# Transposes of a finished sequence one product later, and attention operations at other places of five hand-written orders

## The chip, the cores and the metric

One core of a Trainium2 chip runs the whole block in one launch. The metric is the device time of the launch in microseconds; the median of three runs of the kernel before is 1027.97 us (1027.09 to 1028.59). Its engines are TensorE (PE; weight loads are shown apart as PEld), VectorE (DVE), ScalarE (ACT), GpSimd (POOL) and SyncE (SP), which here only issues DMAs. Each runs its own list of instructions in order and waits on semaphores.

## What is computed

Sixteen sequences of 512 tokens with 128 features pass an attention block and a feed-forward block, each between two layer norms and with a residual:

```python
x = x + _layernorm(_L0_attn_ref(_layernorm(x), W_q, b_q, W_k, b_k, W_v, b_v, W_o, b_o, rel_k_table, rel_v_table))
x = x + _layernorm(_L0_ffn_ref(_layernorm(x), router_w, router_bias, sw1, sw3, sw2, ew1, ew2))
```

The attention has 16 heads of 8 features, a causal mask, and a learned term for the distance between query and key, clipped to -2..2, in the scores and in the values:

```python
scores = jnp.einsum('bhqd,bhkd->bhqk', Qh, Kh)
scores = (scores + jnp.einsum('bhqd,qkd->bhqk', Qh, rel_k)) / scale
scores = jnp.where(causal[None, None], scores, -1e9)
attn = jax.nn.softmax(scores, axis=-1)
out = jnp.einsum('bhqk,bhkd->bhqd', attn, Vh) + jnp.einsum('bhqk,qkd->bhqd', attn, rel_v)
```

The feed-forward block adds a shared part, `silu(xf @ sw1) * (xf @ sw3) @ sw2`, and eight experts with a gelu, of which a token takes the two with the highest sigmoid scores, weighted by these.

## The kernel before

**Attention.** It runs as 19 steps, t = 0 to 18 (class `Step`). In a step four sequences are in work at different stages: F (sequence t: first norm, queries and keys), A (t-1: scores and their row maxima, values), B (t-2: exponentials, causal mask, probabilities times values) and C (t-3: the last part of these, output projection, norm, residual, second norm, router logits). In the first and last steps some stages are empty: step 17 has no F and no A.

A full step has 20 rounds (four groups of five). In each round PE writes two units of scores s (L1520, and their masks, L1541), of which DVE takes the row maximum (L1129), and two units e of scores transposed (L1498), of which ACT takes the exponential (L800) and POOL clears the masked part (L642); both have three banks of PSUM in rotation. PE then multiplies probabilities with values (L1558). The dictionary `AT` names the round in which every other use of a PSUM bank stands on PE:

- `xT` and `xn2`: the transposes of the normalised rows (L1566) of stages F and C
- `m1`, `m0`: transposes of the row maxima of either half of the heads, which ACT copies to `mT` (L885) and SP sends on by DMA into the stacked queries `qs` (L471), behind the key stacks (L457)
- `av0` to `av3`: transposes of the results of group 0 to 3, which DVE then divides and writes to `o_tok` (L1177 to L1189); `oT` (L1566) and `oproj` (L1606): transposes and output projection of these
- `q`, `k`, `v0`, `s_tok`, `e_sums`, `logits`: the projections, the scores of the two neighbouring positions, sums of exponentials, and the router

The order of each engine's list around these is written by hand: on DVE `maxima(lo, hi)` does row maxima lo to hi-1, on ACT `exps(lo, hi)` the exponentials, on POOL `masks(lo, hi)` the masks, and a call between two of these has its place there. The norms are done by DVE (`ln1_bn`, `y_bn`, `x1_bn`: BN_STATS, L1087; `aggregate`: BN_AGGR, L1092) and POOL (`normalise`: variance L621, subtraction, power and product to L626; the sum of residual and y, L702). `max_half` (L1151 to L1158) forms the maximum m of a half of the heads and the differences d of the near scores to it, of which ACT takes the exponential (`p_near_exp`, L892). In step 17 DVE also does the routing: `gates_scores` and `gates_second` find a token's best and second-best expert, `gates_shares` their weights.

**Feed-forward.** Then follow the 16 sequences with ten units each (`UNITS`: two of the shared part, eight of the experts). For each unit PE does the first products (`first`, three matmuls for an expert, six for the shared part, L1675), ACT the activation (L1002, L1006), DVE the hidden rows (L1437, L1438, L1442), ACT and POOL split them in a high part (L990) and a low part (L722), and PE does the second products (`second`, three matmuls, L1710) five units later (`LAG`). At the end of a sequence ACT copies its sum (fT, L983), PE transposes it (`end_transpose`, L1718), DVE takes its statistics (L1368, L1371), POOL the variance and the power (L734, L738), DVE scales it (L1381) and POOL adds the residual (L744).

## Time and profile before

| | |
|---|---|
| median of three runs | 1027.97 us |
| profiled execution | 1024.06 us, of which the span of the instructions is 1022.3 us |
| busy: PE, DVE, POOL, ACT, PEld | 886.1, 840.7, 728.1, 672.2, 515.8 us |
| DMA | 74.93 MB, mean 73 GB/s |
| attention steps | until 740 us, a full step 41.43 us |
| feed-forward stage | 740 to 1022 us, a sequence 15.9 us |

The rows are of that one execution; times count from its first instruction. In a row of the timeline stand the start, how long the engine was on it, the engine, the line, the operation with what it writes and reads, how many such instructions in a row, and in brackets how long the engine stood idle before and what it is thought to have waited for. Instructions of one engine can overlap by some hundredths, so a start counts for more than an end.

### The profile page before, as it was taken

The page shows a single profiled execution, that of the slowest core. Times are in us where ns is not written, and L with a number is a line of the kernel's source. Part 1 is how long each engine was busy: PE and PEld are TensorE (multiplying, and loading weights), DVE is VectorE, ACT ScalarE, POOL GpSimd, SP SyncE. Part 2 cuts the span into 40 slices and gives each one's busy share as a digit, 9 for nine tenths or more (in the row PEclk, how much of TensorE's full clock was granted, in tenths as well). Part 3 has the DMA queues.
Part 4 walks back from the last instruction along what each step waited for, and adds up shares of the span by engine and source line. Part 5 has one row for each costly group of instructions (what it writes and reads, how often), then busy time and mean ns, then how long its engine had stood idle before and what let it go on. Part 6 is the DMA issues. An engine that isn't in the chain of part 4 may idle for free. (4 is left out here: it accounts for less than half of the span.)

```text
span 1022.3 us, 23461 instructions
## 1 busy us (share of the span) xinstructions
PE 886.1 (87%) x7655; PEld 515.8 (50%) x7655; DVE 840.7 (82%) x1948; ACT 672.2 (66%) x1305; POOL 728.1 (71%) x940
## 2 busy tenths in 40 slices
PE   2778889889889899898988988987668999999995
PEld 0324444444444444444444444432257888787784
DVE  5578888888988888888888898888558888888884
ACT  2038677777676776767777767666256767767674
POOL 4135686866867768678686686665367898998987
PEclk9959999999999999999999999999879999999998
DMA  2710110111101101011010110102314555546541
GB/s 49 172 44 33 36 45 32 48 34 41 47 32 45 42 33 51 29 44 45 31 48 33 42 48 30 45 20 57 122 63 135 178 158 176 163 146 181 158 165 31
DMA packets 64004, 74.93 MB, mean 73 GB/s; under 512 B 10032, under 2 KB 39600, under 8 KB 63904
## 3 DMA queue, kind: packets, MB, share of 16 engines
q1 hardware_dynamic: 61536, 73.17, 22.5%
q8 instruction: 56, 0.92, 0.4%
q10 hardware_dynamic: 2368, 0.48, 0.3%
q14 instruction: 44, 0.36, 0.1%
HBM read 43.75 MB, written 8.65 MB: 51 GB/s over the span
## 5 line engine op out<-in xcount | busy, mean ns | idle before, releaser
L1129 DVE TENSOR_REDUCE mx<-ps_s 128x1 f32<-128x512 f32 (+2 forms) x640 | 409.4, 682 | 82.8 <-PE ps_s L1541 82.3
L800 ACT ACTIVATE prob<-ps_e 128x512 f32<-128x512 f32 x640 | 349.5, 606 | 101.6 <-PE ps_e L1498 101.4
L642 POOL TENSOR_SCALAR_AFFINE_SELECT prob<-prob 128x516 f32<-128x516 f32 (+1 forms) x320 | 174.8, 571 | 139.6 <-ACT prob L800 139.6
L1520 PE MATMUL ps_s<-ks,qs 63*128 63x512 f16 (+3 forms) x1024 | 224.7, 312 | 47.0 <-DVE mx L1129 31.9
L1498 PE MATMUL ps_e<-qs,ks 64*128 64x512 f16 (+3 forms) x1024 | 210.6, 304 | 3.7 <-ACT prob L800 1.7
L722 POOL TENSOR_TENSOR hidden_low<-hidden,hidden_high 128x512 fp32r<-128x512 f32 x144 | 189.8, 1341 | 22.3 <-ACT hidden_high L990 21.0
L1558 PE MATMUL ps_av<-prob,vp 128*32 128x512 f32 (+3 forms) x2048 | 181.5, 450 | 4.3 <-POOL prob L642 4.2
L1520 PEld LDWEIGHTS ps_s<-ks,qs 63*128 63x128 f16 x1024 | 67.2, 95 | 183.6 <-DVE mx L1129 82.1
L990 ACT CAST hidden_high<-hidden 128x512 fp32r<-128x512 f32 x160 | 98.5, 615 | 60.5 <-DVE hidden L1438 27.0
L1541 PE MATMUL ps_s<-masked_at,below_r 64*128 64x128 bf16 (+3 forms) x640 | 103.6, 211 | 0.0
L1541 PE MATMUL ps_s<-masked_at,below 64*128 64x130 bf16 (+3 forms) x640 | 91.8, 213 | 0.0
L1498 PEld LDWEIGHTS ps_e<-qs,ks 64*128 64x128 f16 x1024 | 67.9, 94 | 29.9 <-ACT prob L800 18.5
L1442 DVE TENSOR_TENSOR hidden<-gate_rows,ps_e 128x512 f32<-128x512 f32 x96 | 62.9, 680 | 13.7 <-ACT ps_e L1006 13.4
L1558 PEld LDWEIGHTS ps_av<-prob,vp 128*32 128x32 f32 x2048 | 47.3, 109 | 52.5 <-issue 27.3
L1541 PEld LDWEIGHTS ps_s<-masked_at,below_r 64*128 64x128 bf16 x640 | 59.9, 97 | 18.3 <-issue 2.0
L1006 ACT ACTIVATE ps_e<-ps_e 128x512 f32<-128x512 f32 x96 | 55.8, 581 | 8.0 <-PE ps_e L1675 8.0
L1541 PEld LDWEIGHTS ps_s<-masked_at,below 64*128 64x128 bf16 x640 | 53.1, 97 | 13.4 <-issue 2.2
L672 POOL TENSOR_TENSOR v_near<-v_near,p 128x256 f32<-128x256 f32 x64 | 39.1, 632 | 18.8 <-ACT p L892 12.4
L624 POOL TENSOR_TENSOR rs<-var,neg_half 128x4 f32<-128x4 f32 x48 | 48.9, 1020 | 3.8
L621 POOL TENSOR_SCALAR var<-mv 128x4 f32<-128x4 f32 x48 | 10.1, 210 | 53.2 <-DVE mv L1092 50.9
L1566 PEld LDWEIGHTS ps_misc<-ident,av_s 128*128 128x128 f32 x256 | 27.7, 144 | 32.5 <-issue 29.3
L1566 PE MATMUL ps_misc<-ident,av_s 128*128 128x128 f32 x256 | 43.1, 292 | 1.0 <-ACT av_s L865 1.0
(188 smaller groups left out, 1857.2 us busy)
## 6 DMA issues: line engine op xcount, KB each, us to landing
gate_rows<-gates_dram SPq DMA_DIRECT2D x128, 256.0 KB, 3.6
qs<-qh SPq DMA_DIRECT2D x128, 32.0 KB
qs<-ql SPq DMA_DIRECT2D x128, 32.0 KB
xnT_dram<-oT SPq DMA_DIRECT2D x16, 256.0 KB, 2.0
xeT<-xnT_dram SPq DMA_DIRECT2D x16, 256.0 KB, 2.7
out<-result SPq DMA_DIRECT2D x16, 256.0 KB, 2.3
v_near<-v_back SPq DMA_DIRECT2D x16, 254.0 KB
ks<-kh SPq DMA_DIRECT2D x124, 32.0 KB
```

The costliest lines, as they stand in the source:

```text
L642: pool.affine_select(out=v, in_=v, compare_op=ALU.is_ge, fill=0.0, base=-2, pattern=cols, channel_multiplier=-1).then_inc(S["p_masked"], 1)
L722: pool.tensor_tensor(hidden_low[hid(f, i)][:, :].bitcast(F32R), hidden[hid(f, i)][:, :], hidden_high[hid(f, i)][:, :], ALU.subtract).then_ ...
L800: act.activation(prob[g % 2][:, u, b, :], ps_e[bank][:, :], ACT.Exp, scale=SCALE).then_inc(S["e_done"], 1)
L990: act.copy(hidden_high[hid(f, i)][:, :].bitcast(F32R), hidden[hid(f, i)][:, :]).then_inc(S["high_ready"], 1)
L1006: act.activation(front[k % 4][:, :], front[k % 4][:, :], ACT.Gelu).then_inc(S["act_ready"], 1)
L1129: dve.tensor_reduce(out, src, AX.X, ALU.max).then_inc(s_free[bank], 1)
L1442: dve.tensor_tensor(hidden[hid(f, i)][:, :], gate_rows[:, k, :], front[k % 4][:, :], ALU.mult).then_inc(S["hidden_ready"], 1)
L1498: last = pe.matmul(scores[:, at:at + WIDTH[kt]], ks[par][rows, pr, P * kt:P * kt + P], qs[par][rows, pr, P * kt:SEQ], start=True, stop=True)
L1520: pe.matmul(scores[:, at:at + P * (qt + 1)], qs[par][rows, 2 * g + off, P * qt:P * qt + P], ks[par][rows, 2 * g + off, 0:P * (qt + 1)], st ...
L1541: last = pe.matmul(diagonals(both[b], u, part), (below if b == part else below_r)[rows, :], columns, start=False, stop=(part == 1))
L1558: last = pe.matmul(ps_av[32 * j:32 * j + 32, P * kt:SEQ], vp[par][:, kt, 4 * g + j, :], prob[g % 2][:, u, j % 2, at:at + w], start=(kt == ...
L1566: last = pe.transpose(dst(i), src(i), unit)
```

## The change

The dictionary of rounds and the lists of POOL, ACT, DVE and PE are changed; no operation is added or removed, and no shape, buffer or queue. The diff, cut to the lines that the text speaks of:

```diff
-AT = {"e_sums": 1, "av2": 2, "m1": 4, "v0": 5, "av3": 6, "xT": 6, "s_tok": 7, "oT": 7, "q": 9,
-      "k": 10, "oproj": 11, "av0": 14, "m0": 15, "av1": 17, "xn2": 18, "logits": 19}
+AT = {"e_sums": 1, "av2": 2, "m1": 4, "v0": 5, "av3": 6, "xT": 6, "oT": 7, "q": 9, "s_tok": 10, "k": 10,
+      "oproj": 11, "av0": 11, "m0": 16, "av1": 17, "xn2": 18, "logits": 19}
```

POOL's list:

```diff
-                masks(0, 3)
+                masks(0, 2)
                 if st.F:
                     normalise(st, st.f, xn[:, :, :], tiles(xr[:, st.seq(st.f), :]), mv1, var1, rs1,
                               "stats1").then_inc(S["xn_ready"], 1)
-                masks(3, 10)
+                masks(2, 10)
                 if st.F:
                     split(st)
-                masks(10, 12)
                 if st.C:
                     own.mark(normalise(st, st.c, y[:, :, :], y[:, :, :], mv2, var2, rs2, "stats2"))
...
-                masks(12, 15)
+                masks(10, 14)
                 if st.C:
                     normalise(st, st.c, xn2[:, :, :], tiles(xr[:, st.c, :]), mv3, var3, rs3,
                               "stats3").then_inc(S["xn2_ready"], 1)
-                masks(15, 16)
+                masks(14, 16)
```

ACT's list:

```diff
-                exps(2, 3)
                 if st.B:
                     p_near_exp(st, st.b, 1)
-                exps(3, 7)
+                exps(2, 6)
                 if st.B:
                     mT_out(st, st.b, 1)
-                exps(7, 9)
+                exps(6, 9)
...
+                exps(33, 34)
                 if st.A:
                     mT_out(st, st.a, 0)
-                exps(32, 35)
```

DVE's list:

```diff
-                if st.F:
-                    ln1_bn(st)
                 maxima(0, 2)
...
-                maxima(3, 7)
+                maxima(3, 6)
+                if st.F:
+                    ln1_bn(st)
+                maxima(6, 7)
                 if st.F:
                     aggregate(st1, mv1, "stats1")
...
                 maxima(10, 11)
+                if st.t0 == NSEQ + 1:
+                    gates_second(0, EARLY)
+                maxima(11, 12)
...
-                maxima(11, 13)
-                if st.t0 == NSEQ + 1:
-                    gates_second(0, EARLY)
-                maxima(13, 18)
+                maxima(12, 19)
                 if st.A:
                     s_tok_out(st)
...
                 if st.C:
                     x1_bn(st)
-                maxima(30, 32)
+                maxima(30, 31)
                 if st.C:
                     aggregate(st3, mv3, "stats3")
-                maxima(32, 36)
+                maxima(31, 34)
                 if st.B:
                     av_tok_out(st, st.b, 1)
```

PE, feed-forward stage:

```diff
+                    if i == LAG + 1 and f.s0 > 0:
+                        end_transpose(f, -1)
+
                     if i >= LAG or f.s0 > 0:
                         second(f, i - LAG)
-                    if i == LAG and f.s0 > 0:
-                        end_transpose(f, -1)
```

Further moves on ACT, not shown: the key differences kd stand two exponentials earlier and one later, the copies of av1 and xn2 one unit later or earlier, the copy of m0 (`mT_out(st, st.a, 0)`) two exponentials later, as AT's round 16 wants.

The last part of a steady step on DVE and the head of the next: maxima of scores (mx), statistics and aggregate of x1 (BN_STATS and BN_AGGR, the first pair), and the statistics of the new sequence. Before:

```order
L1087 BN_STATS st<-xr 128x6 x4
L1129 TENSOR_REDUCE mx<-ps_s 128x1 x2
L1092 BN_AGGR mv<-st 128x2 x4
L1129 TENSOR_REDUCE mx<-ps_s 128x4 x2
L1129 TENSOR_REDUCE mx<-ps_s 128x2 x2
L1177 TENSOR_TENSOR den<-ps_misc,p_near 128x4x4
...
L1129 TENSOR_REDUCE mx<-ps_s 128x4 x2
L1087 BN_STATS st<-xr 128x6 x4
L1129 TENSOR_REDUCE mx<-ps_s 128x1 x2
L1151 TENSOR_REDUCE mx<-mx 128x8
```

And after (line numbers of DVE are three lower):

```order
L1084 BN_STATS st<-xr 128x6 x4
L1126 TENSOR_REDUCE mx<-ps_s 128x1
L1089 BN_AGGR mv<-st 128x2 x4
L1126 TENSOR_REDUCE mx<-ps_s 128x1
L1126 TENSOR_REDUCE mx<-ps_s 128x4 x2
...
L1126 TENSOR_REDUCE mx<-ps_s 128x4 x2
L1126 TENSOR_REDUCE mx<-ps_s 128x1 x2
L1148 TENSOR_REDUCE mx<-mx 128x8
...
L1126 TENSOR_REDUCE mx<-ps_s 128x2 x2
L1084 BN_STATS st<-xr 128x6 x4
L1126 TENSOR_REDUCE mx<-ps_s 128x1
L1089 BN_AGGR mv<-st 128x2 x4
```

One of the two maxima between statistics and aggregate of x1 has moved behind the aggregate, and the statistics of the new sequence from the step's first maxima to the last maximum ahead of their aggregate.

DVE in step 17, from the end of the best experts' choice: den, num, rden and o_tok are the tokens of group 3, sel to one (L1260 to L1263 before) the second choice, y the output projection. Before:

```order
L1245 TENSOR_TENSOR one<-one,best 128x448
L1177 TENSOR_TENSOR den<-ps_misc,p_near 128x4x4
L1179 TENSOR_TENSOR num<-ps_misc,near 128x4x32
L1184 RECIPROCAL rden<-den 128x32
L1189 TENSOR_TENSOR o_tok<-num,rden 128x4x64
L1260 SCALAR_TENSOR_TENSOR sel<-one,sel 128x448
...
L1263 TENSOR_TENSOR one<-one 128x448
L1197 TENSOR_TENSOR y<-ps_s,bo 128x512
```

After:

```order
L1242 TENSOR_TENSOR one<-one,best 128x448
L1257 SCALAR_TENSOR_TENSOR sel<-one,sel 128x448
...
L1260 TENSOR_TENSOR one<-one 128x448
L1174 TENSOR_TENSOR den<-ps_misc,p_near 128x4x4
L1176 TENSOR_TENSOR num<-ps_misc,near 128x4x32
L1181 RECIPROCAL rden<-den 128x32
L1186 TENSOR_TENSOR o_tok<-num,rden 128x4x64
L1194 TENSOR_TENSOR y<-ps_s,bo 128x512
```

The seven operations of the second choice have moved from behind the tokens to ahead of them.

PE at the end of a sequence in the feed-forward stage: second products into ps_av, transposes of fT, first products into ps_e. Before:

```order
L1710 MATMUL ps_av<-hidden_low,w_high 128x512
L1716 REGISTER_ALU
L1718 MATMUL ps_misc<-ident,fT 128x128 x4
L214 REGISTER_ALU
L1675 MATMUL ps_e<-xe_high,w_high 128x512
L1675 MATMUL ps_e<-xe_low,w_high 128x512
L1675 MATMUL ps_e<-xe_high,w_low 128x512
L1698 REGISTER_ALU
L1710 MATMUL ps_av<-hidden_high,w_high 128x512
```

After (line numbers of PE are six lower):

```order
L1704 MATMUL ps_av<-hidden_low,w_high 128x512
L214 REGISTER_ALU
L1669 MATMUL ps_e<-xe_high,w_high 128x512
L1669 MATMUL ps_e<-xe_low,w_high 128x512
L1669 MATMUL ps_e<-xe_high,w_low 128x512
L1710 REGISTER_ALU
L1712 MATMUL ps_misc<-ident,fT 128x128 x4
L1692 REGISTER_ALU
L1704 MATMUL ps_av<-hidden_high,w_high 128x512
```

The transposes have moved behind the three first products that followed them.

## Rows read from the trace of the kernel before

**Rows 1.** Windows: busy time by engine in three stretches, clock, DMA share, GB/s

```profile
core 0: us, PE busy (x) PEld busy (x) DVE busy (x) ACT busy (x) POOL busy (x), PEclk, DMA share, GB/s
274.10:315.53 41.43, 37.36 (x412) 18.74 (x409) 36.06 (x91) 30.06 (x61) 30.65 (x45) 1.00 0.12 40
686.60:727.00 40.40, 30.11 (x234) 11.62 (x234) 26.48 (x58) 24.24 (x50) 25.05 (x37) 0.87 0.16 43
913.92:929.82 15.90, 15.51 (x71) 12.53 (x70) 13.87 (x28) 11.28 (x22) 14.44 (x13) 1.00 0.52 164
```

**Rows 2.** Waits of the whole run: us in total, times, longest us

```profile
DVE mx L1129 <- PE ps_s L1541: 82.3, 123, 7.9
PEld ps_s L1520 <- DVE mx L1129: 82.1, 145, 2.2
```

**Rows 3.** Timeline, DVE, head of a steady step

```profile
274.17 0.86 DVE L1087 BATCH_NORM_STATS2 st<-xr 128x6 f32<-128x128 f32 x4
274.95 1.27 DVE L1129 TENSOR_REDUCE mx<-ps_s 128x1 f32<-128x512 f32 x2
...
280.79 0.69 DVE L1129 TENSOR_REDUCE mx<-ps_s 128x1 f32<-128x512 f32 x1 [0.34 <-PE ps_s L1541]
281.40 0.37 DVE L1092 BATCH_NORM_AGGREGATE mv<-st 128x2 f32<-128x6 f32 x4
```

**Rows 4.** Timeline, ACT, same step: exponential 6 and the copy of m1

```profile
280.52 0.60 ACT L800 ACTIVATE prob<-ps_e 128x512 f32<-128x512 f32 x1 [0.99 <-PE ps_e L1498]
281.11 0.58 ACT L885 COPY mT<-ps_misc 8x512 f16<-8x512 f16 x1
```

**Rows 5.** Line 1158 in the whole run: ns min/median/max, first and last start

```profile
L1158 DVE SCALAR_TENSOR_TENSOR d<-m,s_tok x64: 177/194/1077, 55.0 to 687.6; 128x32 f32<-128x32 f16 x64
```

**Rows 6.** Timeline, POOL then PE, same step: normalised xn and its transposes

```profile
284.47 1.04 POOL L626 TENSOR_TENSOR xn<-xn,rs 128x512 f32<-128x512 f32 x1
...
285.65 0.63 PE L1566 MATMUL ps_e<-ident,xn 128*128 128x128 f32 x4 [0.91 <-ACT prob L800]
```

**Rows 7.** Timeline, tail of the same step: DVE, POOL, PE, SP

```profile
305.12 0.86 DVE L1087 BATCH_NORM_STATS2 st<-xr 128x6 f32<-128x128 f32 x4
...
307.09 0.38 DVE L1092 BATCH_NORM_AGGREGATE mv<-st 128x2 f32<-128x6 f32 x4
...
304.78 1.64 POOL L642 TENSOR_SCALAR_AFFINE_SELECT prob<-prob 128x516 f32<-128x516 f32 x3
307.66 0.20 POOL L621 TENSOR_SCALAR var<-mv 128x4 f32<-128x4 f32 x1 [1.24 <-DVE mv L1092]
...
311.35 0.63 PE L1566 MATMUL ps_misc<-ident,y 128*128 128x128 f32 x4 [0.75 <-POOL y L626]
...
310.89 1.24 SPq L471 DMA_DIRECT2D qs<-mT  x2
```

**Rows 8.** Timeline, step 17: DVE, PE, POOL

```profile
700.16 0.62 DVE L1260 SCALAR_TENSOR_TENSOR sel<-one,sel 128x448 f32<-128x448 f32 x1
...
707.70 0.69 DVE L1197 TENSOR_TENSOR y<-ps_s,bo 128x512 f32<-128x512 f32 x1 [2.76 <-PE ps_s L1606]
...
717.13 0.86 DVE L1087 BATCH_NORM_STATS2 st<-xr 128x6 f32<-128x128 f32 x4
...
700.38 0.93 PE L1566 MATMUL ps_e<-ident,o_tok 128*128 128x128 f32 x4 [2.92 <-DVE o_tok L1189]
...
718.72 0.19 POOL L621 TENSOR_SCALAR var<-mv 128x4 f32<-128x4 f32 x1 [0.35 <-DVE mv L1092]
```

**Rows 9.** Timeline, end of a feed-forward sequence: DVE, then PE

```profile
913.92 1.37 DVE L1381 TENSOR_SCALAR y<-ps_av,mv,rs 128x128 f32<-128x128 f32 x4 [0.34 <-POOL rs L738]
...
925.55 0.88 DVE L1368 BATCH_NORM_STATS2 st<-ps_misc 128x6 f32<-128x128 f32 x4
...
929.82 1.05 DVE L1381 TENSOR_SCALAR y<-ps_misc,mv,rs 128x128 f32<-128x128 f32 x3 [0.33 <-POOL rs L738]
...
921.82 0.66 PE L1718 MATMUL ps_misc<-ident,fT 128*128 128x128 f32 x4 [0.39 <-ACT fT L983]
```

More of the change, by code:

```diff
@@ L949, in step @@
                     k_out(st)
[L950 removed]
+                exps(20, 22)
                 if st.F:
                     kd_out(st, 0)
[L953 to L954 removed]
+                exps(22, 32)
                 if st.F:
                     kd_out(st, 1)
[L957 removed]
                 if st.B:
                     av_out(st, st.b, 1)
[L960 removed]
+                exps(32, 33)
+                if st.t0 == NSEQ + 2:
+                    ffn_part(Ffn(0), 0, FIRST)
+                exps(33, 34)
                 if st.A:
                     mT_out(st, st.a, 0)
[L963 removed]
+                exps(34, 35)
+                if st.C:
+                    xn2T_out(st)
+                exps(35, 36)
                 if st.A:
                     p_near_exp(st, st.a, 0)
[L966 to L970 removed]
+                exps(36, 39)
                 if st.C:
                     logits_out(st)
[L973 removed]
+                exps(39, 40)
                 if st.B:
                     av_out(st, st.b, 2)
[L976 removed]
                 if st.t0 == 0:
@@ L1302, in step @@
                     gates_scores(0, EARLY)
-                maxima(3, 7)
+                maxima(3, 6)
+                if st.F:
+                    ln1_bn(st)
+                maxima(6, 7)
                 if st.F:
                     aggregate(st1, mv1, "stats1")
-                maxima(7, 9)
-                maxima(9, 10)
+                maxima(7, 10)
                 if st.A:
@@ L1319, in step @@
                     split_rows_low(Ffn(0), 0)
-                maxima(11, 13)
-                if st.t0 == NSEQ + 1:
-                    gates_second(0, EARLY)
-                maxima(13, 18)
+                maxima(12, 19)
                 if st.A:
                     s_tok_out(st)
-                maxima(18, 22)
+                maxima(19, 22)
                 if st.C:
@@ L1332, in step @@
                     aggregate(st2, mv2, "stats2")
-                maxima(23, 24)
+                maxima(23, 25)
                 if st.A:
                     max_half(st, st.a, 0)
-                maxima(24, 25)
                 if st.t0 == NSEQ + 1:
                     gates_shares(0, EARLY)
-                maxima(25, 28)
                 if st.B:
                     av_tok_out(st, st.b, 0)
-                maxima(28, 30)
+                maxima(25, 30)
                 if st.t0 == NSEQ + 2:
@@ L1346, in step @@
                     x1_bn(st)
-                maxima(30, 32)
+                maxima(30, 31)
                 if st.C:
                     aggregate(st3, mv3, "stats3")
-                maxima(32, 36)
+                maxima(31, 34)
                 if st.B:
                     av_tok_out(st, st.b, 1)
-                maxima(36, 40)
+                maxima(34, 40)
                 own.end()
```

12 lines of the change are left out of this document (removed).

## The prediction

> **What bounds the kernel now.** I read the windows first [rows 1]. A full attention step is 41.43 us long and no engine fills it: PE is busy for 37.36 us, DVE for 36.06, ACT and POOL for some 30. In the window of a finished feed-forward sequence PE is busy for 15.51 of 15.90 us. So the attention steps are not bound by the throughput of an engine, and the list of waits tells why [rows 2]: DVE's row maxima wait for PE's scores (82.3 us in 123 waits), and PE's scores wait for DVE's maxima (82.1 us in 145). With three banks of scores the two take turns, and whatever either does in between its units delays the other.
>
> So I followed one steady step (274.10 to 315.53) by its chain. At its head DVE does the four norm statistics of the new sequence (274.17), then the first maxima, and comes to maximum 6 at 280.79 and to the aggregate at 281.40 [rows 3]. GpSimd normalises from that, ending 285.51, and PE's transposes of xn start at 285.65 after .91 us of waiting; the row names ACT, but the last thing to arrive is POOL's xn, .14 us before [rows 6]. At the tail, statistics of x1 start on DVE at 305.12 and the aggregate at 307.09, with two maxima between; POOL, which had waited 1.24 us for that aggregate, normalises from 307.66, and PE's transposes of it start at 311.35 after .75 us of waiting [rows 7]. The logits, the last two scores and the next step's head follow that. This chain ends each step, and it is the same in the 13 steps 3 to 15; steps 2 and 16, where a part of the work is missing, share about half of it each, so I count 14 steps.
>
> **The change, part by part.** The listing of the order shows each move where the diff puts it, so "it does not do what it says" needs no chance.
>
> *The statistics leave the step's head.* Before, they stand between the last maximum of one step and the first of the next and take .78 us of issue (274.17 to 274.95) [rows 3]. After, they stand behind maximum 5, before maximum 6. The aggregate behind maximum 6 has the same work ahead of it, so it gains only what DVE waited there, .34 us [rows 3], for scores that PE now writes earlier. I take .37 (six maxima and the half maximum end .78 earlier, the statistics then cost .78, and the .34 us wait is gone with .03 of issue). What reaches the tail is less, since DVE and PE wait for each other in between. ACT takes some back: the copy of m1 to SBUF stood behind exponential 6 (280.52, then the copy at 281.11) and now stands ahead of it [rows 4]. The copy needs PE's transposes of m1, so exponential 6 ends one copy later (.58 us), and PE's unit 9, which needs its bank, with it. I carry half of the .37, .19 us, to the statistics of x1; the bounds are 0.37 (all of it) and -.58 (the whole copy passes on, and nothing of the gain).
>
> *The aggregate of x1 comes one maximum earlier.* From 305.12 to 307.09 are .78 of statistics and two maxima of .60; one of these goes behind. That is .60 us for POOL, if POOL is free: it had waited 1.24 us, but now does four masks after x1's addition instead of three, and one mask is 1.64/3 = .55 [rows 7]. So POOL can start 1.24 - .55 = .69 us earlier, plus what x1 itself gains. DVE's side is .60 + .19 = .79. The smaller of the two, .69 to .79, decides; I take **.70 per step**. PE had .75 us of waiting there [rows 7], so it can take all of that. Bounds: 1.24 - .55 + .37 = 1.05 above; .60 - .58, nearly 0, below.
>
> *The other moves* (s_tok, av0, m0, av1, keys, exponentials of p) I cost at nothing. Each stands at another round beside work that waits anyway, and the sets of DVE operations ahead of x1's statistics are the same. The cover of m0 is SP's queue: the DMAs of mT go out at 310.89 [rows 7], after the key stacks that SP issues one by one ahead of them, so ACT's copy, two exponentials (1.2 us) later, is not the last to come. If that cover went, a late mT would hold back the next step's first exponentials by up to .6 us.
> One cost is open. The DVE operation that forms the differences d from two inputs lasts from 177 ns to 1077 ns, 194 in the median [rows 5], and max_half, to which it belongs, now meets other work of POOL. The Trainium skill ("SBUF — State Buffer", Who interferes with whom) says that a DVE instruction with two SBUF inputs contends with a GpSimd instruction that reads SBUF. By it the steady step could gain or lose as much as that row's spread; the sum by it would be the same with .9 us a step to either side, which the row cannot place.
>
> *Step 17* has no new sequence and no scores, and there DVE does the routing instead. The second choice of experts (seven operations from 700.16 to 707.70 - 2.76 = 704.94, so 4.78 us [rows 8]) stood behind the tokens of attention part 3 and now stands ahead of them. These tokens are on the path: PE waited 2.92 us for o_tok and started at 700.38, DVE waited 2.76 us for the output projection until 707.70, statistics of x1 started at 717.13, and POOL waited .35 us for their aggregate until 718.72 [rows 8]. Before, the seven operations filled the time in which DVE would have idled for the projection. After, that idle time is longer and the seven are ahead of it. DVE does the rest (y, its statistics, the shares, the tokens of part 0, x1) in the same order, so all of it comes 4.78 us later. Queued behind them on DVE are the tokens, and PE with its exponential units waits for these. I take **+4.8 us**; bounds 3.5 (a part of the following waits was for work that is not delayed) and 5.5 (one mask more behind x1's addition becomes the last).
>
> *The transposes of the feed-forward stage.* PE waited for ACT's copy of fT, .39 us at 921.82 [rows 9]. Moved behind the next three products, that wait goes. But DVE's scaling of the finished sequence starts at 913.92 and at 929.82, 15.90 us apart [rows 9], and I can follow that whole period without PE: scale, silu and the gated hidden rows on DVE, the hidden_high copy and the gelu on ACT, statistics on DVE, the power on POOL, for which the scale waits .34 and .33 us. PE runs 15.51 busy in it. So I take **0**: PE's wait moves to the second products behind. The transposes come three products later, but DVE's statistics that read them start at 925.55, 3.1 us after the transposes end now (921.82 + .66) [rows 9]. Bounds: -5.5 us (rival B), and +1 if the statistics become late after all.
>
> The sum against the profiled run of 1024.06 us: 14 x .70 = 9.8 less, 4.8 more, 0 in the last stage, so 5.0 us less, 1019.1. That run lies 3.9 us under the median of the timed runs (1027.97); I take the same difference there, **1022.97, say 1023.0 us**.
>
> **The rivals.**
> *A, the forecast*: 1023.0, own range 1018.5 to 1027 (per step .45 to 1.0, step 17 from 3.5 to 5.5).
> *B, the feed-forward stage is bound by PE.* PE is 15.51 of 15.90 us busy [rows 1]. If its idle time counts, 14 sequences gain .39 each, 5.5 us: 1023.0 - 5.5 = 1017.5. For it: the busy share. Against it: the chain without PE that adds up to 15.90. The Trainium skill ("Perfetto Trace Analysis", Identifying the Most-Contended Engine) says to improve the engine of the highest occupancy first, which speaks for B, but also that busy matmuls of TensorE say little, which speaks against it; PEld is at 12.53 here [rows 1].
> *C, slower.* The copy of m1 ahead of exponential 6 makes PE's unit 9 late in each step by .58, and the score behind it on PE and DVE's maximum with it. Then the .60 of the aggregate is given back, the steady gain is 0, and step 17 stands alone: 1027.97 + 4.8 = 1032.8. It decides as soon as a step gains less than 4.8/14 = .34 us. For it: DVE and PE wait for each other in most rounds [rows 2]. Against it: ACT has 11 us of slack in a step, and waited .99 us for PE ahead of that very exponential [rows 4].
> *D, step 17 is hidden.* If PE is held up there by ACT's exponentials and not by o_tok, the 4.8 us are free: 1023.0 - 4.8 = 1018.2. The 2.92 us that PE waited for o_tok speak against it.
> *E, the whole gain of the head lasts.* 1.05 us per step: 14 x 1.05 - 4.8 = 9.9 less, 1018.1.
>
> **How the numbers follow.** A .47, B .08, C .18, D .11, E .16. The range must leave out no more than 2 in 10: down to 1014.5 it takes in B, D and E with some of their spread, up to 1030.5 all of A and a third of C. About 0.2% (2.1 us) is what a measurement of this kernel can tell from no change: faster is below 1025.9, slower above 1030.0. Of A .43 is faster and .04 the same; B, D and E are faster (.35); of C .13 is slower and .05 the same. Faster .78, same .09, slower .13.
>
> **What would show it.** In a steady step of the changed kernel: a period of about 40.7 us instead of 41.43; the aggregate of x1 1.4 us behind its statistics instead of 2.0; PE's wait for y at the transposes of xn2 about as before or gone. If A is right, step 17 is about 45.2 us long instead of 40.40 and PE's wait for o_tok there is some 7.7 us. In the last stage DVE's scales still come 15.9 us apart, and PE's wait stands at a second product. Wrong would be: PE waiting for ACT's exponential 6 or POOL waiting for masks ahead of xn2 in each step (C); scales 15.5 us apart (B); a step 17 of 40 to 41 us (D).

## The result and the profile after

The changed kernel takes 1015.51 us (median of four runs, 1014.53 to 1016.83) against 1027.53 us before (four runs, 1026.19 to 1028.59): the ratio is 0.9889, with a 95% interval of 0.9874 to 0.9904. That is 12.0 us less, where 5.0 were forecast. The time lies inside the range, but the gain is 2.4 times the forecast one.

The windows of the changed kernel, of the same steady step, of step 17 and of one feed-forward sequence, with the same columns as [rows 1]:

```profile
core 0: us, PE busy (x) PEld busy (x) DVE busy (x) ACT busy (x) POOL busy (x), PEclk, DMA share, GB/s
271.80:312.11 40.31, 36.50 (x411) 18.40 (x412) 35.29 (x91) 30.25 (x62) 30.57 (x46) 1.00 0.12 41
674.18:718.28 44.10, 29.13 (x234) 11.40 (x232) 25.65 (x59) 23.41 (x48) 25.08 (x37) 0.84 0.14 39
905.93:921.84 15.91, 15.72 (x71) 12.56 (x70) 13.87 (x27) 11.16 (x22) 14.45 (x13) 1.00 0.54 167
```

The steady step is 40.31 us long, 1.12 less than before, where .70 was forecast. A feed-forward sequence is as long as it was, although PE now is busy in .21 us more of it. Step 17 has become 4.3 us longer, as foreseen. Its window in [rows 1] ends .5 us later than the step; between the same events as here (from ACT's first exponential of the step to that of the next) it was 39.82 us long before:

```profile
686.65:726.47 39.82, 30.11 (x234) 11.62 (x234) 26.45 (x58) 23.66 (x49) 25.05 (x37) 0.87 0.16 43
```

The tail of a steady step, from POOL's norm of y on, in the changed kernel (POOL, then DVE, then PE); the rows of before are [rows 7]:

```profile
296.87 0.19 POOL L621 TENSOR_SCALAR var<-mv 128x4 f32<-128x4 f32 x1 [0.59 <-DVE mv L1089]
...
300.53 1.27 POOL L701 TENSOR_TENSOR xr<-xr,y 128x512 f32<-128x512 f32 x1
301.76 2.24 POOL L642 TENSOR_SCALAR_AFFINE_SELECT prob<-prob 128x516 f32<-128x516 f32 x4
304.08 0.19 POOL L621 TENSOR_SCALAR var<-mv 128x4 f32<-128x4 f32 x1
...
301.83 0.87 DVE L1084 BATCH_NORM_STATS2 st<-xr 128x6 f32<-128x128 f32 x4
...
303.21 0.37 DVE L1089 BATCH_NORM_AGGREGATE mv<-st 128x2 f32<-128x6 f32 x4
...
307.87 0.63 PE L1560 MATMUL ps_misc<-ident,y 128*128 128x128 f32 x4 [0.29 <-POOL y L626]
```

Counted from the step's first exponential (274.33 before, 271.80 after), the statistics of x1 on DVE start at 30.03 us instead of 30.79, the aggregate at 31.41 instead of 32.76, POOL's variance for xn2 at 32.28 instead of 33.33, and PE's transposes of xn2 at 36.07 instead of 37.02. POOL's wait of 1.24 us for that aggregate is gone: it now comes from its fourth mask straight to the variance. So POOL has become the last at this place, as the forecast said it might, but from an earlier x1.

Where x1's earlier start comes from is seen in DVE's half maximum. Before, with POOL's rows beside it (DVE, then POOL):

```profile
298.87 0.37 DVE L1092 BATCH_NORM_AGGREGATE mv<-st 128x2 f32<-128x6 f32 x4
...
300.18 1.14 DVE L1158 SCALAR_TENSOR_TENSOR d<-m,s_tok 128x32 f32<-128x32 f16 x2
...
298.79 1.03 POOL L642 TENSOR_SCALAR_AFFINE_SELECT prob<-prob 128x516 f32<-128x516 f32 x2
299.91 0.20 POOL L621 TENSOR_SCALAR var<-mv 128x4 f32<-128x4 f32 x1
300.19 1.09 POOL L622 TENSOR_TENSOR y<-y,mv 128x512 f32<-128x512 f32 x1
```

After:

```profile
297.96 0.27 DVE L1151 SCALAR_TENSOR_TENSOR m<-mx,s_best 128x32 f16<-128x32 f32 x1
298.26 0.29 DVE L1155 SCALAR_TENSOR_TENSOR d<-m,s_tok 128x32 f32<-128x32 f16 x2
...
297.14 1.04 POOL L622 TENSOR_TENSOR y<-y,mv 128x512 f32<-128x512 f32 x1
298.26 1.07 POOL L624 TENSOR_TENSOR rs<-var,neg_half 128x4 f32<-128x4 f32 x1
```

Two things stood there that the forecast left out of its sum. POOL had the aggregate of y at 299.24 (298.87 + .37) but did masks 10 and 11 until 299.82 first. And DVE's two operations that form d lasted 1.14 us, until POOL's subtraction ended (301.32 and 301.28). After the change m, the operation ahead of d, meets only the end of the subtraction (they end at 298.23 and 298.18) and lasts .27; d meets POOL's power and lasts .29.

**The execution that the forecast was summed on.** The first profiled run of the kernel before (1024.06 us) lay 3.5 us under its median. A second profiled execution of the same kernel (1026.91 us, below as before_again) shows a place where executions differ: not a steady step, which is 41.43 us in both, but step 3. Windows of step 3 in the first execution, then of step 3 and a steady step in the second:

```profile
109.11:150.05 40.94, 37.16 (x415) 18.87 (x413) 35.06 (x87) 30.29 (x61) 30.03 (x45) 1.00 0.12 40
```

```profile
110.42:153.35 42.93, 39.15 (x415) 19.34 (x413) 35.14 (x88) 30.37 (x61) 29.80 (x44) 0.94 0.11 38
235.89:277.32 41.43, 37.36 (x410) 18.76 (x408) 36.06 (x91) 30.06 (x62) 30.65 (x45) 1.00 0.12 40
```

The granted clock of TensorE is 1.00 in the one and 0.94 in the other, and the step is 2.0 us longer. The changed kernel's step 3 is 40.11 us long at 1.00. Against this second execution the span falls from 1025.2 to 1014.3 us, and it adds up: step 3 2.82 less, the twelve steps 4 to 15 13.38 less, step 16 .49 more, step 17 4.15 more, all ahead of step 3 and the feed-forward stage .66 more: 10.90 less.

### The profile page after: what moved, and what is told of

The parts are those of the page before. It is cut to its first block and busy times, and to the rows that moved or that the text cites. A ratio compares the mean times of both kernels' runs of the same rounds, so it can differ in the third digit from the quotient of the medians.

```text
span 1014.3 us, 23461 instructions
## 1 busy us (share of the span) xinstructions
PE 880.0 (87%) x7655; PEld 514.2 (51%) x7655; DVE 827.8 (82%) x1948; ACT 672.4 (66%) x1305; POOL 727.6 (72%) x940
## 5 line engine op out<-in xcount | busy, mean ns | idle before, releaser
L1492 PE MATMUL ps_e<-qs,ks 64*128 64x512 f16 (+3 forms) x1024 | 205.7, 304 | 19.9 <-ACT prob L799 18.5
L1535 PE MATMUL ps_s<-masked_at,below_r 64*128 64x128 bf16 (+3 forms) x640 | 101.4, 211 | 0.0
```

What stands on the lines that cost most here:

```text
L1492: last = pe.matmul(scores[:, at:at + WIDTH[kt]], ks[par][rows, pr, P * kt:P * kt + P], qs[par][rows, pr, P * kt:SEQ], start=True, stop=True)
L1535: last = pe.matmul(diagonals(both[b], u, part), (below if b == part else below_r)[rows, :], columns, start=False, stop=(part == 1))
```

## The experiments

All lengths of a step are from ACT's first exponential of it to that of the next. "Period" is the steady step at clock 1.00, 41.43 us in the kernel before and 40.31 in the changed one.

**The kernel before, once more** (before_again, no edit).

> The kernel before, unchanged, for a second profiled execution. Its first one (1024.06 us) lay 3.5 us under the median of its timed runs (1027.53), while the changed kernel's lay 0.5 above its own. Theory: the 12.0 us between the medians are some 8 us of work that the two traces show (13 steady steps of 41.43 and 40.31 us, step 17 of 39.82 and 44.10) and some 4 us in which the first execution was a lucky one, before step 3, where PE waits for DMAs (kl into the key stacks, up to 8.7 us). Then this trace has steady steps of 41.43 us and a later start of step 3 than 109.1 us, by 2 to 5 us. Rival: the steps themselves differ between executions; then this trace shows a period over 41.43, by 0.2 us or more.

Measured: 1028.76 us (median of 10 runs; ratio 1.0012, 0.9998 to 1.0026), profiled at 1026.91. The period is 41.43, and step 3 starts at 110.4. The theory's place was only partly right: step 3 starts 1.3 us later, not 2 to 5. Between the two spans are 2.9 us, of which 1.3 lie ahead of step 3, 2.0 in it, at a lower clock, and .4 come back later. The rival is out. Finer windows at the head and at the end of that step 3:

```profile
108.00:110.00 2.00, 0.84 (x11) 0.25 (x5) 1.95 (x6) 1.08 (x2) 0.44 (x1) 0.94 0.04 12
110.00:112.00 2.00, 2.00 (x11) 0.50 (x7) 1.09 (x2) 1.08 (x2) 2.00 (x6) 0.50 0.12 42
112.00:114.00 2.00, 2.00 (x18) 0.70 (x20) 1.29 (x6) 1.18 (x4) 0.66 (x1) 0.70 0.14 49
...
149.00:151.00 2.00, 1.93 (x22) 1.52 (x20) 1.30 (x3) 1.84 (x5) 2.00 (x2) 0.93 0.26 102
151.00:153.00 2.00, 2.00 (x22) 0.87 (x20) 1.25 (x3) 1.48 (x4) 1.19 (x3) 0.50 0.11 41
153.00:155.00 2.00, 2.00 (x16) 0.59 (x14) 2.00 (x8) 1.63 (x4) 1.38 (x3) 0.71 0.13 43
```

The clock falls to its lower level (0.50, so 1.2 GHz) twice: shortly before 110 us, at the head of the step, and shortly before 151, at its end; each time it is back some 3 us later. The head costs the larger part: PE comes to its next wait, at the transposes of xn, 12.18 us into the step (122.60) instead of 10.83 (119.94 in the first execution). Ahead of the first fall PE had waited .80 us for DVE, .63 for the key stacks' DMA and .53 for that of mT, but in the first execution it had waited as long (.80, .61 and .54) and the clock stayed. Ahead of the second it had waited .75 us for y at 148.28, but it waits as long in each steady step, and in most of these the clock stays. Why it falls in this one the traces don't tell.

**The transposes alone** (transposes_alone), on the kernel before:

```diff
+                    if i == LAG + 1 and f.s0 > 0:
+                        end_transpose(f, -1)
+
                     if i >= LAG or f.s0 > 0:
                         second(f, i - LAG)
-                    if i == LAG and f.s0 > 0:
-                        end_transpose(f, -1)
```

> The kernel before with only the end transposes moved behind the next first products. Forecast theory: no gain, the scales of finished sequences stay 15.90 us apart and the time is that of before within 0.2%, with PE's wait for fT gone and another in its place. Rival (PE bounds the feed-forward stage): scales 15.5 us apart and some 5.5 us less.

Measured: 1026.80 us (10 runs), ratio 0.999 (0.9974 to 1.0005). The scales of finished sequences are 15.88 to 15.93 us apart, but for the first distance and the last two (15.63, 14.34 and 9.00; before 15.98, 14.37 and 9.03). PE's wait for fT is gone and a smaller one, for POOL's hidden_low, is in its place. From 850 to 1000 us these are PE's only matmul waits, in the kernel before and then here:

```profile
PE ps_misc L1718 <- ACT fT L983: 1.7, 5, 0.4
```

```profile
PE ps_av L1710 <- POOL hidden_low L722: 0.6, 3, 0.2
```

PE waits a third as long, and the stage gains nothing, since PE doesn't set its period. Rival B is out.

**The second choice of experts back behind the tokens** (gates_back), on the changed kernel:

```diff
                 maxima(10, 11)
-                if st.t0 == NSEQ + 1:
-                    gates_second(0, EARLY)
                 maxima(11, 12)
...
+                if st.t0 == NSEQ + 1:
+                    gates_second(0, EARLY)
                 maxima(12, 19)
```

> The changed kernel with one thing undone: in step 17 the second choice of experts stands behind the tokens of attention part 3 again. Theory (the choice is on the path): step 17 is 39.8 us instead of 44.1 and the time 4.3 us less than the changed kernel's, about 1011.2. Rival (the 4.3 us come from other moves in that step, as the two masks behind the addition of x1): step 17 stays above 43 us.

Measured: 1011.31 us (5 runs; ratio to before 0.9844, 0.9821 to 0.9866), 4.2 less than the changed kernel. Step 17:

```profile
674.90:713.34 38.44, 28.16 (x234) 11.01 (x232) 25.47 (x59) 23.40 (x49) 25.05 (x37) 0.87 0.16 45
```

It is 5.7 us shorter than with the choice ahead, and 1.4 shorter than before the change. So the choice is on the path, at more than its 4.78 us of DVE time, and the other moves gave back 1.4 us of it in the same step. In the changed kernel PE waits 7.38 us for o_tok, where some 7.7 were foreseen (2.92 before), and DVE longer for the output projection, 2.76 us before [rows 8]:

```profile
691.43 1.09 PE L1560 MATMUL ps_e<-ident,o_tok 128*128 128x128 f32 x4 [7.38 <-DVE o_tok L1186]
...
698.42 0.69 DVE L1194 TENSOR_TENSOR y<-ps_s,bo 128x512 f32<-128x512 f32 x1 [7.14 <-PE ps_s L1600]
```

**Masks 10 and 11 back ahead of y's norm** (masks_back), on the changed kernel:

```diff
+                masks(10, 12)
                 if st.C:
                     own.mark(normalise(st, st.c, y[:, :, :], y[:, :, :], mv2, var2, rs2, "stats2"))
...
-                masks(10, 14)
+                masks(12, 14)
```

> The changed kernel with masks 10 and 11 ahead of the normalising of y again. Theory 1 (these two masks held POOL back by what the forecast left out): y's variance on POOL starts some 0.5 to 1.0 us later in a steady step, the addition of x1 with it, and the period grows from 40.31 to about 40.7 to 40.9, 5 to 8 us in all. Theory 2 (the excess over the forecast came from DVE, whose differences d lasted 1.03 us before and 0.18 after): the period stays within 0.15 us of 40.31 as long as d stays at 0.2 us.

Measured: 1026.03 us (10 runs; ratio to before 0.998, 0.9965 to 0.9994). Two masks in another place take back 10.5 of the 12.0 us. POOL's variance of y starts .77 us later (25.84 instead of 25.07 into the step), and the addition of x1 with it, as theory 1 said. But POOL's later subtraction also meets m on DVE, which lasts 1.04 us instead of .27 (d keeps its .29), and so DVE comes to x1's statistics .77 us later too (30.80 into the step); POOL and DVE are late by the same amount, and this run doesn't separate them. The sum is larger than either theory had it, and the steps are no longer alike:

```profile
317.97:358.63 40.66, 36.48 (x411) 18.41 (x412) 36.85 (x91) 30.23 (x62) 30.48 (x45) 1.00 0.12 41
358.63:400.63 42.00, 38.73 (x411) 19.41 (x412) 36.03 (x91) 30.22 (x62) 30.79 (x47) 0.92 0.11 40
441.29:481.51 40.22, 36.10 (x411) 18.47 (x412) 36.41 (x91) 30.22 (x61) 30.55 (x46) 1.00 0.12 41
```

At full clock the step is 40.66 us (a step behind a disturbed one 40.22), .35 more than in the changed kernel. Seven of the steps 3 to 15 show a clock of 0.92 to 0.96 and take 40.65 to 42.59. In such a step the windows are, from 25.5 us into it on (step 12):

```profile
507.00:509.00 2.00, 1.04 (x18) 0.31 (x8) 1.93 (x8) 1.08 (x2) 1.84 (x3) 1.00 0.14 49
509.00:511.00 2.00, 1.41 (x22) 0.75 (x23) 2.00 (x4) 1.02 (x2) 1.84 (x3) 0.98 0.14 49
511.00:513.00 2.00, 2.00 (x18) 0.94 (x17) 2.00 (x7) 1.53 (x4) 2.00 (x3) 0.50 0.14 49
513.00:515.00 2.00, 2.00 (x16) 0.69 (x15) 2.00 (x8) 2.00 (x5) 1.15 (x3) 0.50 0.12 40
515.00:517.00 2.00, 2.00 (x12) 0.72 (x4) 0.45 (x1) 0.16 (x1) 1.84 (x3) 0.50 0.12 43
517.00:519.00 2.00, 2.00 (x29) 1.08 (x28) 1.80 (x5) 0.60 (x1) 2.00 (x4) 0.82 0.14 43
```

PE is busy for half of the time for 2 us and for 70% in the next 2; then its clock is 0.50 for some 7 us. PE is busy all that time, and at the end of it DVE and ACT stand idle (busy for .45 and .16 of 2 us from 515 on). What the masks take directly is the smaller part here, at most 13 steps of .35 us or 4.6; the larger one, some 6 of the 10.8 us that steps 3 to 15 lose, comes with the clock. That the waits in the tail bring the falls isn't shown: in step 11 PE is busy for the same 1.05 and 1.40 us of the same two stretches (466.77 to 470.77), and the clock stays at 1.00.

**The largest term of the forecast alone** (aggregate_alone), on the kernel before:

```diff
-                maxima(30, 32)
+                maxima(30, 31)
                 if st.C:
                     aggregate(st3, mv3, "stats3")
-                maxima(32, 36)
+                maxima(31, 36)
```

> The kernel before with only the aggregate of x1 one maximum earlier, the largest term of the forecast. Forecast: POOL's normalising for xn2 starts 0.60 us earlier (it waited 1.24 for DVE) and the period is 40.83. Rival (the gain came from POOL's masks and the aggregate is worth little): 41.2 or more.

Measured: a period of 41.12 us, .31 less; one run of 1021.95 us. POOL's variance does start .62 us earlier (32.70 us into the step), but PE's transposes of xn2 now wait for something else:

```profile
311.01 0.66 PE L1566 MATMUL ps_misc<-ident,y 128*128 128x128 f32 x4 [0.44 <-DVE num L1179]
```

They write a bank that DVE must first have read: the tokens of attention part 1. POOL's y was ready at 310.56, DVE had read the bank at 310.95. The term was worth half of what was forecast, between the forecast and its rival.

**The masks alone** (masks_alone), on the kernel before; the masks ahead of xn stayed as they were:

```diff
-                masks(10, 12)
                 if st.C:
...
-                masks(12, 15)
+                masks(10, 14)
...
-                masks(15, 16)
+                masks(14, 16)
```

> The kernel before with only POOL's masks moved: two ahead of xn, 10 and 11 behind the addition of x1, four ahead of xn2. Theory (POOL's masks 10 and 11 hold y's normalising back, and its longer meeting with DVE makes the differences d slow): y's variance on POOL follows DVE's aggregate at once, 0.5 us earlier than now (25.6 us into the step); d lasts 0.5 us or less instead of 1.03, so DVE comes to x1's statistics 0.5 us earlier; the period is 40.8 to 41.1 at full clock instead of 41.43. Rival (DVE's order bounds the tail, POOL's doesn't): statistics of x1 stay at 30.8 us into the step and the period within 0.1 us of 41.43.

Measured: a period of 41.20 to 41.22 us, .22 less; one run of 1027.09 us, with a clock of 0.96 in step 3 and 0.97 in step 6. The period lies between the theory's range and its rival's. POOL's variance follows DVE's aggregate, .5 us earlier than before, and d is short; but DVE comes to x1's statistics only .2 us earlier. POOL's subtraction has moved, and now m, the operation ahead of d, meets it (DVE, then POOL):

```profile
302.13 0.86 DVE L1153 SCALAR_TENSOR_TENSOR m<-mx,s_best 128x32 f16<-128x32 f32 x1
303.02 0.29 DVE L1157 SCALAR_TENSOR_TENSOR d<-m,s_tok 128x32 f32<-128x32 f16 x2
...
301.90 1.04 POOL L622 TENSOR_TENSOR y<-y,mv 128x512 f32<-128x512 f32 x1
```

It ends .05 us behind POOL's (302.99 and 302.94). The theory was right that d would be short, and it overlooked the operation ahead of d.

**Both moves** (masks_aggregate), on the kernel before.

> The kernel before with both of these moves and nothing else. If they carry the steady gain: a period of 40.3 to 40.6 at full clock. If the statistics at the step's head and the other places carry a part of it: 40.7 or more. On the clock: in the kernel before PE waited 0.75 us for y at the transposes of xn2 and its clock fell to half in one or two of the steps 3 to 15; if that wait is under 0.3 us as in the changed kernel, no step shows a clock below 1.00.

Measured: a period of 40.94 us; one run of 1021.50 us. So the two moves carry .49 of the 1.12 us, and other places the rest. The .49 are nearly the sum of the two, and PE still waits .44 us for the tokens of part 1 at xn2. No step from 3 to 16 shows a clock below 1.00; that this is due to a shorter wait isn't shown, since a kernel below with a wait of .30 has one.

**With the tokens of part 1 two maxima earlier** (masks_aggregate_av1):

```diff
-                maxima(31, 36)
+                maxima(31, 34)
                 if st.B:
                     av_tok_out(st, st.b, 1)
-                maxima(36, 40)
+                maxima(34, 40)
```

> The kernel before with the masks' and the aggregate's moves and a third one: the tokens of attention part 1 behind maximum 33 on DVE instead of 35. In the run of the aggregate alone PE's transposes of xn2 waited 0.44 us for these tokens (they free the bank that xn2 is written to) and not for y. Theory (this bank took back what the two moves gained): the wait for the tokens is gone, xn2 follows POOL's y at 36.2 us into the step, and the period is 40.55 to 40.65 instead of 40.94. Rival (something behind xn2 takes it): 40.85 or more.

Measured: a period of 40.77 us (one run of 1021.33 us, with a clock of 0.96 in steps 3 and 16). PE's wait at xn2 is for y again, .30 us, so the bank was the place; but only half of what was expected came through to the period. The trace shows where the other half went (POOL, then DVE):

```profile
309.69 1.19 POOL L626 TENSOR_TENSOR y<-y,rs 128x512 f32<-128x512 f32 x1
...
309.56 0.43 DVE L1188 TENSOR_TENSOR o_tok<-num,rden 128x256 f32<-128x256 f32 x1
```

POOL's last product of y now starts while DVE forms o_tok, and lasts 1.19 us instead of 1.04; xn2 comes 36.36 us into the step instead of the expected 36.2. The changed kernel has the same meeting (1.15 us).

**With the statistics of the new sequence off the step's head** (masks_aggregate_av1_stats):

```diff
-                if st.F:
-                    ln1_bn(st)
                 maxima(0, 2)
...
-                maxima(3, 7)
+                maxima(3, 6)
+                if st.F:
+                    ln1_bn(st)
+                maxima(6, 7)
```

> The same with a fourth move: the statistics of the new sequence behind maximum 5 instead of at the step's head. If these four carry the steady gain: a period of 40.25 to 40.4, as in the changed kernel (40.31). If the statistics give only what the forecast let through to the tail (0.19): about 40.4 to 40.45. If they give nothing and the exponentials' places on ACT carry the rest: 40.5 or more.

Measured: a period of 40.39 us (one run of 1017.15 us, clock 0.97 in step 3). The statistics are worth .38 us, all of the .37 that the forecast had found at the head and halved on the way. But m still lasts .86 us here.

**With the places of tokens and half maximum** (four_and_tokens), the edit on DVE (on PE, s_tok stands in round 10 and av0 in 11):

```diff
-                maxima(13, 18)
+                maxima(13, 19)
                 if st.A:
                     s_tok_out(st)
-                maxima(18, 22)
+                maxima(19, 22)
...
-                maxima(23, 24)
+                maxima(23, 25)
                 if st.A:
                     max_half(st, st.a, 0)
-                maxima(24, 25)
...
-                maxima(25, 28)
                 if st.B:
                     av_tok_out(st, st.b, 0)
-                maxima(28, 30)
+                maxima(25, 30)
```

> The four moves (masks, aggregate, tokens of part 1, statistics; a period of 40.39 us) and the other places of DVE and PE of the change: s_tok and av0 in rounds 10 and 11, the half maximum behind maximum 24, the tokens of part 0 behind it. ACT's list and the rounds of m0 stay as before, so the copy of m1 stands behind exponential 6. The changed kernel with that copy undone had 39.83. If these places carry the 0.56 us between: a period of 39.8 to 40.0 and x1's statistics 29.6 us into the step instead of 30.2. If ACT's places carry it: 40.3 to 40.5.

Measured: a period of 39.73 us, and one run of 1004.15 us. Step 3 (clock 0.96) and the period:

```profile
110.58:152.13 41.55, 38.01 (x415) 19.30 (x413) 35.17 (x91) 30.57 (x61) 30.38 (x45) 0.96 0.12 39
271.31:311.06 39.75, 36.07 (x410) 18.71 (x408) 34.54 (x91) 30.50 (x62) 30.63 (x45) 1.00 0.12 42
```

These places carry .66 us, and ACT's places aren't needed for it. The half maximum comes later against POOL: m meets only the end of the subtraction (.26), d the power (.29). DVE comes to x1's statistics .94 us earlier (29.27 instead of 30.21 into the step). By the two traces .40 of this arise ahead of y's aggregate (23.75 instead of 24.15 into the step) and .54 behind it, where m is .60 shorter. The places of s_tok, av0 and the half maximum were not tried one by one.

**The aggregate back behind two maxima** (aggregate_back), on the changed kernel:

```diff
-                maxima(30, 31)
+                maxima(30, 32)
                 if st.C:
                     aggregate(st3, mv3, "stats3")
-                maxima(31, 34)
+                maxima(32, 34)
```

> The changed kernel with the aggregate of x1 behind two maxima again. By the trace of the changed kernel POOL now comes to xn2's variance at 32.28 us into the step, after its fourth mask, and DVE's aggregate, 0.60 later, would let it start at 32.45: the period grows by 0.2 us only, to 40.5 (at full clock). By the forecast's sum, in which this term is 0.60, it grows to 40.9.

Measured: a period of 40.50 us, .19 more (one run of 1019.27 us). As read from the changed kernel's trace, POOL with its four masks is nearly as late as DVE, so of the .60 only a part counts. That the period is met to .01 us is in part luck: POOL's variance starts .29 us later (32.57 into the step, not 32.45), and .10 come back because the last product of y no longer meets o_tok (1.04 us instead of 1.15).

**The second choice and the copy of m1 back** (gates_m1_back), on the changed kernel; beside the edit of gates_back:

```diff
-                exps(2, 6)
+                exps(2, 7)
                 if st.B:
                     mT_out(st, st.b, 1)
-                exps(6, 9)
+                exps(7, 9)
```

> The changed kernel with two things undone: the second choice of experts behind the tokens in step 17 again (the run of that alone took 1011.3 us), and the copy of m1 behind exponential 6 again. In the changed kernel DVE comes to the shifted values 10.30 us into a steady step, before 9.94. If that copy is what makes it late and it counts (the forecast's rival C as a term): 9.95 us there and a period of 40.0 to 40.2, 1007 to 1009 us. If other things hold the tail: 9.95 us there, a period of 40.31 and 1011.3 us.

Measured: 1004.47 us (4 runs, 1004.22 to 1007.28); ratio to before 0.9778, 0.9756 to 0.9799. The period is 39.83 us, .48 less than with the copy ahead of exponential 6; the shifted values (`v_back`, which DVE forms from the new values, L1107) come at 9.83 us into the step instead of 10.30. The expected period was 40.0 to 40.2, so the copy costs more than expected. ACT at the copy in the changed kernel, and then here:

```profile
278.31 0.58 ACT L884 COPY mT<-ps_misc 8x512 f16<-8x512 f16 x1 [1.27 <-PE ps_misc L1560]
278.80 1.54 ACT L799 ACTIVATE prob<-ps_e 128x512 f32<-128x512 f32 x3
```

```profile
275.64 0.60 ACT L799 ACTIVATE prob<-ps_e 128x512 f32<-128x512 f32 x1 [0.68 <-PE ps_e L1492]
276.24 0.57 ACT L884 COPY mT<-ps_misc 8x512 f16<-8x512 f16 x1
```

In the changed kernel ACT stood 1.27 us before the copy, for PE's transposes, with exponential 6 behind it. So this move alone costs .48 us a step, and the changed kernel's other places bring more than its period shows. With both undone the kernel is 11.0 us faster than the changed one; with only the moves of four_and_tokens the one run is 11.4 us under the changed kernel's median.

The steady step, move by move (us, at clock 1.00), with the time into the step at which PE's transposes of xn2 start:

| kernel | period | xn2 |
|---|---|---|
| before | 41.43 | 37.02 |
| aggregate alone; masks alone | 41.12; 41.20 | 36.68; 36.80 |
| both | 40.94 | 36.50 |
| and the tokens of part 1 | 40.77 | 36.36 |
| and the statistics | 40.39 | 35.98 |
| and s_tok, av0, half maximum | 39.73 | 35.33 |
| changed kernel (all, the copy of m1 ahead too) | 40.31 | 36.07 |
| changed, copy of m1 back | 39.83 | 35.59 |
| changed, aggregate back; masks back | 40.50; 40.66 | 36.26; 36.42 |

From the start of xn2 to the next step are 4.40 to 4.44 us in the first seven kernels and 4.24 in the other four. So each of these moves acts through the start of xn2, and .17 us of the changed kernel's 1.12 lie behind it. They come with what those four kernels share beyond four_and_tokens: ACT's list but for the copy of m1, the round of m0, POOL's two masks instead of three ahead of xn, and on DVE the tokens of part 3 one maximum later; no run separates these. (Beside what was said ahead of the prediction, the copies of the logits and of av2 stand two and one exponentials later there, and the second part of kd two, not one.) Ahead of xn2 the same places cost .26 us (35.59 against 35.33).

## Why the prediction was right in sign and wrong in size

*How much was missed where.* The forecast had 5.0 us less, and 12.0 were measured. The first two traces differ by 8.1, so 3.0 of the missing 7.0 us were missed in the sum and 4.0 in carrying it over to the medians. Two steps of the prediction failed: that the other moves cost and bring nothing, and that the run that was summed on lies as far from its median before as after the change. That the time still lies inside the range is owed to the room made for B, D and E; the forecast's own range ended at 1018.5.

*What bounds the steps.* Right: no engine's busy time, but the chain through the norm of x1 and xn2. A gain in the start of xn2 came through to the period in all eleven kernels, step after step, while the wait that PE lost in the feed-forward stage brought nothing.

*The statistics at the head, .37, of which half was let through.* The head's figure was right, the halving wrong: the runs with and without differ by .38 in the period. Rival C's mechanism, a copy of m1 that makes ACT and PE wait, was for the most part real, and is worth .48 us a step; the forecast had mixed the two in one term of +.19 (.37 - .48 would be -.11). It didn't decide the sign, since other places brought more.

*The aggregate, .60 to .79, taken as .70 with what the head lets through.* The DVE side was right (.62 measured on POOL's start). What failed was the next step, "PE had .75 us of waiting there, so it can take all of that": PE waited for two things, and with the bank still held by the tokens of part 1 xn2 could start only .34 us earlier. Alone the move was worth .31, and as the last of the changed kernel's .19.

*"The other moves I cost at nothing."* This is the step that made the sum too small. The masks ahead of y's norm weren't in the sum at all, although the row of POOL's variance of y follows two masks that stood between it and DVE's aggregate; alone they are worth .22. The tokens of part 1 are worth .17, the places of s_tok, av0 and the half maximum .66, and .17 come behind xn2 with places that no run separates. The reason given, that the set of DVE operations ahead of x1's statistics is the same, was true of their number and not of their length.

*Fourteen steps.* The gain was counted in 13 steps and in two halves. Only the 13 have it: between the first two traces they give 14.6 us, where .70 in 14 steps are 9.8. Step 2 is 1.1 us longer (39.41 instead of 38.34, at a granted clock of 0.89 instead of 0.93) and step 16 .5 (39.61 instead of 39.12); with the copy of m1 back step 16 is 38.89.

*The open cost.* The row with 177 to 1077 ns [rows 5] was read as a spread that can't be placed. It could have been: POOL's and DVE's rows of the same 2 us show that the operation ends with POOL's subtraction. The Trainium skill's rule ("SBUF — State Buffer", Who interferes with whom) that a DVE instruction with two SBUF inputs contends with a GpSimd instruction that reads SBUF agrees with the places shown here (d 1.14 us before; m .86 in masks_alone and with the four moves, 1.04 in masks_back), and it is a part of this change's gain. Beside POOL's power, whose two inputs lie in SBUF too, d shows no price (.29 us); there the measurement is narrower than the rule. The forecast held this cost as a price of either sign and left it out of the sum.

*Step 17, +4.8.* Measured +4.3 between the first two traces and +4.2 against the second of before. The place, the wait and the sign were right; the second choice alone costs 5.7 (4.2 between the medians) and the other moves give 1.4 back, which was not foreseen. Rival D is out.

*The feed-forward stage, 0.* Right, by the chain without PE.

*The sum against the profiled run.* It was made against an execution 3.5 us faster than the median, and the distance was carried over unchanged. That was the second failure, and the larger one in the result: the changed kernel's profiled run lies not 3.9 us under its median but .5 above it. The second trace of before shows a part of the reason: it runs parts of step 3 at half the clock, 2 us that the changed kernel didn't lose in its trace. Against it the change takes 10.9 us off; the other 1.1 of the 12.0 no trace shows.

*Which case came.* By its size E, 1.05 a step, was nearest (1.12 measured), and half for its reason: the head's gain did last (.38), but the aggregate gave .19 to .31 instead of .69, and the masks, the tokens and the half maximum brought the rest, less what the copy of m1 took.

What stays open is why the clock falls in step 3 of some kernels and executions and not of others. Six of the nine traces with the ACT list of before show a fall at the head of step 3, and none of the five with the changed list (that with masks 10 and 11 ahead of y's norm has one at the step's end). In the 4 us ahead of the step PE was busy for 2.0 to 2.7 us in the nine and for 3.3 to 3.4 in the five. But the three of the nine without a fall have 2.0, so this can't be the whole reason, and no run was made on this alone.

## What to carry to other kernels

When a chain through several engines sets a step, ask at each place for the second thing that is waited for, a bank, a mask, a copy, before a gain is passed on, and cost each moved operation by what it will run beside. Where an operation's duration varies from place to place, put the other engine's rows beside it before calling it a spread. And compare the granted clock of the same stretch in two executions before a sum is made against one of them.

## What the runs showed of the hardware

DVE operations on two inputs in SBUF that take .2 to .3 us (m, or the two of d) lasted .86 to 1.14 us beside POOL's subtraction of 128x512 elements, and ended within .05 us of it. Beside POOL's power of 128x4, which takes as long (1.07 us), d kept its .29 us. The other way round, POOL's product of 128x512 lasted 1.15 to 1.19 us instead of 1.04 where it started while DVE's o_tok (two inputs in SBUF, .43 us) ran.

In the steps 3 to 16 TensorE's granted clock, where it fell, fell to 0.50 and came back some 3 to 7 us later; a unit's matmul of 512 columns then took .60 us instead of .39. In the kernel before two falls in one step made it 2.0 us longer, of which the one at its head took 1.35. In the kernel with masks 10 and 11 put back a fall of some 7 us made a step 1.3 to 1.8 us longer. The falls came after stretches in which PE had waited, but not after each of them.
